# Local attention on one core: GpSimd adds the two rotated parts of q, TensorE turns q in four transposes, and the work in a slot stands in a new order

## The chip, the cores and the metric

The program runs on one core of one Trainium2 chip. The metric is the device time of one execution in microseconds (us). TensorE (PE in the profile) multiplies matrices, VectorE (DVE) and ScalarE (ACT) read its results out of PSUM, GpSimd (POOL) works on SBUF.

## The reference

The program computes four blocks one after the other on 16 sequences of 256 tokens with 128 features: a linear attention, a local transformer of two layers, a causal attention and a mixture of experts. Only the attention part of the two local layers is touched by the change:

```python
h = shift_token(x)
qkv = h @ wqkv
q, k, v = jnp.split(qkv, 3, axis=-1)        # 8 heads of 64
q = l2norm(q) * qs
k = l2norm(k) * ksc
q, k = rotary_xpos(q, k)                    # q*cos*scale + rotate_half(q)*sin*scale
o = local_attention(q, k, v)                # windows of 64, softmax over masked scores
x = x + o @ wo
```

## The kernel before

The local attention treats one sequence after the other, `s` from 0 to 15, in each of two layers. A sequence has two tiles `j` of 128 tokens and four pairs of heads `c`. The attention of one pair is one **slot**; so four slots (c = 0, 1, 2, 3) make the period of one sequence. While sequence `s` is attended to, the projections, norms and rotations of sequence `s + 1` are prepared in the same slots. Each engine runs its part `slot(l, s, u, c, past, ahead)` in the order in which it is written, and waits on semaphores only. The order of work is therefore written out by hand, once for each engine. `ahead` is true for s = 0 to 14.

What a slot holds on TensorE: `score` (four score matrices a head pair, L604), `weigh` (weights times v of two slots earlier, L626), `turn` (transposes of the weights of one slot earlier, L613), and one or two of `values` (v, L571), `project` (q and k of one tile, L566), `project_o` (L594), `turn_q` (L578) and `turn_k` (L586).

The preparation of a tile goes through all engines:

- `project` on TensorE fills the bank of q and the bank of k.
- `square` (ScalarE), `sum_squares` (VectorE, L836 and L838) and `roots` (ScalarE, L722 and L723) make the factors of the norm.
- `rotate_q` (VectorE, L846 and L848) writes two parts, `rot_q[j][:, 0]` (q times cos) and `rot_q[j][:, 1]` (swapped halves times sin). q is not scaled by its norm here. TensorE transposes both parts into the same place in PSUM and so adds them: eight transposes for a tile.
- `scale_k` (VectorE, L843) writes the single buffer `k_unit`; `rotate_k` (GpSimd) makes the two parts of k (L508, L510) and adds them (L513); TensorE transposes the sum, four transposes for a tile.
- `take_q` (ScalarE, L727) and `take_k` (VectorE, L853) copy the transposed tiles to SBUF.

All of `turn_q`, `turn_k`, `values` and `project_o` go through one PSUM bank, `R_BANK`. Its uses follow each other as q1, k1, v0, q0, v1, k0, y (the digit is the tile, y is `project_o`); each waits until the one before has been read.

GpSimd has three things to do in the slots: `normalise` (two multiplications of the weights by the inverse sum, L519), `rotate_k`, and in slot 3 `shift`, which writes the shifted input of sequence `s + 2` (L498, L501). TensorE's `turn` waits for `normalise`, `project` for `shift` (tile 0), `turn_k` for `rotate_k`. VectorE's part in a slot begins with `invert` (the reciprocal that `normalise` waits for) and `mask` (L862, four operations that read the scores).

Before the slots of a layer stands `prologue`, which prepares both tiles of sequence 0 with nothing beside it.

Of the kernel before, what the change touches and what calls it, by code (L numbers as in the profile page):

```python
# [10 lines left out]
ALU = mybir.AluOpType  # L11
AX = mybir.AxisListType.X

P = 128
# [366 lines left out]
def local_transformer(nc, M, dram):  # L381

    ctx = ExitStack()
    with ctx:
# [37 lines left out]
        scored, neg_ready, exped, inv_ready, weights_ready = (sem("b_" + s) for s in ("scored", "neg_ready", "exped", "inv_ready", "weights_ready"))  # L422
        turned_a, turned_b, a_read, b_read, pv_made, o_read = (sem("b_" + s) for s in ("turned_a", "turned_b", "a_read", "b_read", "pv_made", "o_read"))
        own_squares, own_ln, own_rot = (sem("b_own_" + s) for s in ("squares", "ln", "rot"))
        spare = sem("b_spare")
        c_w_steps = sem("b_c_w_steps")
        wo_loaded, ffn_loaded = sem("b_wo_loaded"), sem("b_ffn_loaded")
# [55 lines left out]

        @block.gpsimd
        def _(pool):
            for s in (h_ready, k_rotated, weights_ready):
                pool.sem_inc(s, C)
            for u in range(2):
                nc.gpsimd.memset(h_fea[u][:, :], 0.0).then_inc(tables_ready, 1)
# [15 lines left out]
            def rotate_k(l, s, j):  # L505
# [6 lines left out]
                own_p.link(last)  # L512
                nc.gpsimd.tensor_tensor(rot_k[j][:, 0, :], rot_k[j][:, 0, :], rot_k[j][:, 1, :], ALU.add).then_inc(k_rotated, 1)  # L513

            def normalise(l, s, c):
                pool.wait_ge(inv_ready, C + pair_of(l, s, c) + 1)
                for j, (a, b) in enumerate(KEYS):
                    w = prob[c % 2][:, :, a:b]
                    nc.gpsimd.tensor_tensor(w, w, inv_sum[c % 2][:, :, j:j + 1].broadcast_to([P, 2, b - a]), ALU.mult).then_inc(weights_ready, 1)  # L519

            def prologue(l):
                shift(l, 0, 0, None)
                shift(l, 1, 1, None)
                for j in range(TILES):
                    rotate_k(l, 0, j)

            def slot(l, s, u, c, past, ahead):
                if c == 3 and ahead:
                    shift(l, s + 2, u, r_place(l, s, "v1"))
                if c or past:  # L530
                    b, _, k = earlier(s, u, c, 1)
                    normalise(l, b, k)
                if c in (1, 2) and ahead:
                    rotate_k(l, s + 1, c - 1)

            def drain(l, s, u):
                normalise(l, s, PAIRS - 1)
# [16 lines left out]
        def _(pe):  # L554
# [16 lines left out]
                mm(bank(R_BANK), h_fea[u][:, j * P:(j + 1) * P], M.b_wqkv[:, l, 2 * INNER:3 * INNER], start=True, stop=True).then_inc(r_filled, 1)  # L571

            def turn_q(l, s, j, place):
                pe.wait_ge(q_rotated, C + tile(l, s, j) + 1)
                pe.wait_ge(r_read, C + place)
                for c in range(CH):
                    for w in range(2):
                        last = mm(bank(R_BANK)[:, c * P:(c + 1) * P], rot_q[j][:, w, c * P:(c + 1) * P], M.ident[:, :], is_transpose=True,  # L578
                                  start=(w == 0), stop=(w == 1))
                last.then_inc(r_filled, 1)  # L580

            def turn_k(l, s, j, place):
# [54 lines left out]
            def slot(l, s, u, c, past, ahead):  # L637
                at = lambda use: r_place(l, s + 1 if c == 3 else s, use, ahead)
                score(l, s, u, c, at("v0") if c == 0 else None)
                if c == 0:  # L640
                    values(u, l, 0, at("v0"))
                if c == 1:
                    values(u, l, 1, at("v1"))
                if c == 2 and past:
                    project_o(l, s - 1, 1 - u, at("y"))
                if c == 3 and ahead is not None:
                    turn_q(l, s + 1, 1, at("q1"))
                if c > 1 or past:
                    b, v, k = earlier(s, u, c, 2)
                    weigh(l, b, v, k, at("v1") if c == 2 else None)  # L650
                if c == 1 and ahead:
                    project(l, s + 1, 1 - u, 1)
                if c == 3 and ahead:
                    project(l, s + 2, u, 0)
                if c == 3 and ahead is not None:
                    turn_k(l, s + 1, 1, at("k1"))
                if c or past:
                    b, _, k = earlier(s, u, c, 1)
                    turn(l, b, k)
                if c == 0 and ahead:  # L660
                    turn_q(l, s + 1, 0, at("q0"))
                if c == 1 and ahead:
                    turn_k(l, s + 1, 0, at("k0"))

# [42 lines left out]
        def _(act):  # L707
# [17 lines left out]
            def take_q(u, j, place):  # L725
                act.wait_ge(r_filled, C + place + 1)
                a(q_fea[u][:, :, j * P:(j + 1) * P], bank(R_BANK).rearrange("p (c n) -> p c n", c=CH), ACT.Copy).then_inc(r_read, 1)  # L727

            def take_values(u, j, place):
                act.wait_ge(r_filled, C + place + 1)  # L730
                a(v_tok[u][:, j, :], bank(R_BANK), ACT.Copy).then_inc(r_read, 1)
# [20 lines left out]
            def prologue(l):  # L752
                for j in range(TILES):
                    square(l, 0, j)
                    roots(l, 0, 0, j)
                    take_q(0, j, r_before(l, f"q{j}"))
                square(l, 1, 0)

            def slot(l, s, u, c, past, ahead):
                at = lambda use: r_place(l, s + 1 if c == 3 else s, use, ahead)  # L760
                if c == 0:
                    take_values(u, 0, at("v0"))
                if c == 1:
                    take_values(u, 1, at("v1"))
                if c == 2 and ahead:
                    roots(l, s + 1, 1 - u, 1)
                if c == 3 and ahead is not None:
                    take_q(1 - u, 1, at("q1"))
                exponents(l, s, c)
                if c == 0 and ahead:  # L770
                    roots(l, s + 1, 1 - u, 0)
                if c == 1 and ahead:
                    square(l, s + 1, 1)
                if c or past:
                    b, _, k = earlier(s, u, c, 1)
                    take_turned(l, b, k)
                if c == 3 and ahead:
                    square(l, s + 2, 0)
                if c == 0 and ahead:
                    take_q(1 - u, 0, at("q0"))  # L780
                if c > 1 or past:
                    b, v, k = earlier(s, u, c, 2)
                    take_o(l, b, v, k)
# [34 lines left out]
        def _(dve):  # L818
# [62 lines left out]
            def prologue(l):  # L881
                for j in range(TILES):
                    sum_squares(l, 0, j)
                    scale_k(l, 0, 0, j)
                    rotate_q(l, 0, j)
                    take_k(0, j, r_before(l, f"k{j}"))

            def slot(l, s, u, c, past, ahead):
                at = lambda use: r_place(l, s + 1 if c == 3 else s, use, ahead)
                if c == 2 and ahead:  # L890
                    take_k(1 - u, 0, at("k0"))
                if c or past:
                    b, _, k = earlier(s, u, c, 1)
                    invert(l, b, k)
                mask(l, s, u, c)
                if c == 0 and ahead:
                    sum_squares(l, s + 1, 0)
                    rotate_q(l, s + 1, 0)
                    scale_k(l, s + 1, 1 - u, 0)
                if c == 2 and ahead:  # L900
                    scale_k(l, s + 1, 1 - u, 1)
                    rotate_q(l, s + 1, 1)
# [2 lines left out]
                if c or past:  # L905
                    b, _, k = earlier(s, u, c, 1)
                    take_turned(l, b, k)
                if c == 1 and ahead:
                    sum_squares(l, s + 1, 1)
                if c == 2 and past:  # L910
# [1017 lines left out]
```

## Time and profile before

| | |
|---|---|
| median of 3 runs | 2322.62 us (2316.07 to 2325.77) |
| the profiled execution | 2328.03 us |
| its span | 2326.2 us |
| mean granted clock of TensorE | 0.941 |
| busy over the span | PE 1962.3 us, DVE 1303.9 us, ACT 1102.5 us, POOL 774.1 us |

In a timeline, each row has a start, a duration until the last result is there, and in brackets the time that the engine was idle before it and what ended that; consecutive matmuls overlap by less than 0.1 us.

### The profile page before, as it was taken

The numbers are of one execution on the slowest core, as the hardware profiler recorded it, in microseconds if no ns is written. First come the engines' busy times: TensorE is split into PE (matmuls) and PEld (weight loads), VectorE is DVE, ScalarE is ACT, GpSimd is POOL, SyncE is SP. The second block draws the span as 40 slices with busy tenths as digits, with TensorE's granted clock in tenths as the row PEclk, the third lists the DMA queues.
The fourth block names the chain that finished last, engine by engine and source line by source line (L and its number), as shares of the span: only waits on it lengthen the run. The fifth ranks groups of instructions, "written<-read, shape, count | busy, mean of one in ns | idle before, by whom it ended". The sixth has DMA issues, their size and how long they took to land. (4 is left out here: it accounts for less than half of the span.)

```text
span 2326.2 us, 43486 instructions
## 1 busy us (share of the span) xinstructions
PE 1962.3 (84%) x12450; PEld 1399.3 (60%) x12450; DVE 1303.9 (56%) x4660; ACT 1102.5 (47%) x3479; POOL 774.1 (33%) x985
## 2 busy tenths in 40 slices
PE   3765788888897788888898999998989889999997
PEld 2553455555533455555534677776767679898887
DVE  4775566666433566666434666666666655444444
ACT  2442465556542565565543656565666634121111
POOL 0001555655401455556501433343434400000140
PEclk8776899999998899999999999999999999999999
DMA  3000000000000000000001000000000000000000
GB/s 107 27 27 23 1 1 0 0 0 0 1 5 10 0 0 0 0 0 0 0 0 74 2 1 0 0 0 0 0 0 0 1 1 1 1 5 5 5 5 18
DMA packets 15408, 18.62 MB, mean 8 GB/s; under 512 B 1776, under 2 KB 13680, under 8 KB 14832
## 3 DMA queue, kind: packets, MB, share of 16 engines
q1 hardware_dynamic: 15344, 17.86, 2.3%
q8 instruction: 28, 0.46, 0.1%
q14 instruction: 36, 0.29, 0.0%
HBM read 15.76 MB, written 2.10 MB: 8 GB/s over the span
## 5 line engine op out<-in xcount | busy, mean ns | idle before, releaser
L1022 POOL TENSOR_TENSOR c_prob<-c_prob,c_inv_sum 128x256 f32<-128x256 f32 (+1 forms) x256 | 206.5, 828 | 360.3 <-DVE c_inv_sum L1307 360.3
L1215 ACT ACTIVATE c_prob<-c_prob,c_neg 128x128 f32<-128x128 f32 (+1 forms) x512 | 226.7, 444 | 127.4 <-DVE c_neg L1316 127.4
L519 POOL TENSOR_TENSOR b_prob<-b_prob,b_inv_sum 128x256 f32<-128x256 f32 (+1 forms) x256 | 179.0, 721 | 317.9 <-DVE b_inv_sum L869 310.7
L740 ACT ACTIVATE b_prob<-b_prob,b_neg 128x128 f32<-128x128 f32 (+1 forms) x512 | 211.6, 417 | 16.5 <-DVE b_neg L862 16.5
L1316 DVE CUSTOM_DVE_ANT_0 c_prob<-banks,mask_c 128x128 f32<-128x128 f32 (+1 forms) x512 | 152.1, 354 | 93.8 <-PE banks L1083 93.8
L862 DVE CUSTOM_DVE_ANT_0 b_prob<-banks,d_w,b_root 128x128 f32<-128x128 f32 (+1 forms) x512 | 165.3, 379 | 66.4 <-PE banks L604 63.3
L1540 PEld LDWEIGHTS banks<-d_w,d_hid 128*128 128x128 f32 x1536 | 177.9, 192 | 3.3
L1540 PE MATMUL banks<-d_w,d_hid 128*128 128x128 f32 x1536 | 178.2, 275 | 0.0
L1587 ACT ACTIVATE d_hid<-banks 128x512 f32<-128x512 f32 x96 | 57.2, 598 | 232.6 <-PE banks L1473 232.2
L566 PE MATMUL banks<-b_wqkv,b_h 128*128 x256 | 134.6, 651 | 31.8 <-POOL b_h L501 31.8
L578 PE MATMUL banks<-ident,b_rot 128*128 128x128 f32 x512 | 74.8, 293 | 81.8 <-DVE b_rot L848 74.0
L875 DVE COPY b_prob_t<-banks 128x384 f32<-128x384 f32 x128 | 71.2, 556 | 120.8 <-PE banks L613 120.0
L1083 PE MATMUL banks<-c_qk 64*128 64x128 f32 (+1 forms) x1024 | 119.1, 351 | 12.6 <-DVE c_qk L1301 11.9
L1301 DVE COPY c_qk<-banks 128x512 f32<-128x512 f32 x128 | 88.4, 691 | 67.8 <-PE banks L1067 67.8
L578 PEld LDWEIGHTS banks<-ident,b_rot 128*128 128x128 f32 x512 | 59.1, 149 | 105.0 <-issue 89.0
L613 PE MATMUL banks<-ident,b_prob 128*128 128x128 f32 x768 | 109.9, 280 | 11.6 <-POOL b_prob L519 11.6
L1471 PE MATMUL banks<-d_x_lo,d_w_hi 128*128 128x512 f32 x256 | 107.7, 421 | 9.5 <-DVE d_hid L1702 3.7
L626 PE MATMUL banks<-b_prob_t,b_v 128*64 128x256 f32 (+1 forms) x1024 | 114.0, 344 | 1.5 <-ACT b_o_fea L750 1.3
L626 PEld LDWEIGHTS banks<-b_prob_t,b_v 128*64 128x64 f32 x1024 | 63.5, 138 | 83.1 <-issue 63.2
L604 PE MATMUL banks<-b_k_fea,b_q_fea 64*128 64x128 f32 (+1 forms) x1024 | 107.5, 329 | 6.2 <-DVE b_k_fea L853 6.2
L746 ACT ACTIVATE b_prob_t<-banks 128x384 f32<-128x384 f32 x128 | 62.6, 489 | 103.5 <-PE banks L613 103.3
L1092 PE MATMUL banks<-ident,c_prob 128*128 128x128 f32 x768 | 108.7, 279 | 2.9 <-POOL c_prob L1022 2.9
(252 smaller groups left out, 4667.3 us busy)
## 6 DMA issues: line engine op xcount, KB each, us to landing
d_w<-in_d_w SPq DMA_DIRECT2D x2, 2048.0 KB, 10.4
x_fea<-in_x_fea SPq DMA_DIRECT2D x16, 128.0 KB, 2.3
x_tok<-in_x SPq DMA_DIRECT2D x16, 128.0 KB, 2.2
b_wqkv<-in_b_wqkv SPq DMA_DIRECT2D x1, 1536.0 KB, 8.0
d_w<-in_c_w SPq DMA_DIRECT2D x1, 1536.0 KB, 11.3
out_x<-b_wo SPq DMA_DIRECT2D x4, 256.0 KB, 2.2
out_x<-a_wkv SPq DMA_DIRECT2D x4, 256.0 KB, 2.3
b_w<-in_b_w SPq DMA_DIRECT2D x2, 341.0 KB, 3.5
```

The costliest lines, as they stand in the source:

```text
L519: nc.gpsimd.tensor_tensor(w, w, inv_sum[c % 2][:, :, j:j + 1].broadcast_to([P, 2, b - a]), ALU.mult).then_inc(weights_ready, 1)
L566: last = mm(bank(Q_BANK + part), h_fea[u][:, j * P:(j + 1) * P], M.b_wqkv[:, l, part * INNER:(part + 1) * INNER], start=True, stop=True)
L578: last = mm(bank(R_BANK)[:, c * P:(c + 1) * P], rot_q[j][:, w, c * P:(c + 1) * P], M.ident[:, :], is_transpose=True, start=(w == 0), stop= ...
L613: last = nc.tensor.transpose(bank(b)[:, t * P:(t + 1) * P], prob[c % 2][:, h, t * P:(t + 1) * P], M.ident[:, :])
L626: last = mm(bank(PV)[h * LO_D:(h + 1) * LO_D, at], v_tok[u][:, j, g * LO_D:(g + 1) * LO_D], prob_t[c % 2][:, h, weights], start=(j == 0), ...
L740: a(w, w, ACT.Exp, bias=neg[c % 2][:, k:k + 1], scale=-1.0, accum_out=row_sum[c % 2][:, h, j:j + 1]).then_inc(exped, 1)
L862: v.tensor_tensor_reduce(prob[c % 2][:, h, lo:hi], bank(SCORES + h)[:, a:b], M.mask_b[:, a:b], root[u][:, j, 2 * c + h:2 * c + h + 1], 3e3 ...
L1022: nc.gpsimd.tensor_tensor(w, w, inv_sum[c % 2][:, :, j:j + 1].broadcast_to([P, 2, b - a]), ALU.mult).then_inc(S["weights_ready"], 1)
L1083: last = mm(bank(SCORES + h)[:, at], qk[c % 2][rows, 0, queries], qk[c % 2][rows, 1, 0:keys], start=True, stop=True)
L1215: a(w, w, ACT.Exp, bias=neg[c % 2][:, k:k + 1], scale=-1.0, accum_out=row_sum[c % 2][:, h, j:j + 1]).then_inc(S["exped"], 1)
L1316: v.tensor_tensor_reduce(prob[c % 2][:, h, lo:hi], bank(SCORES + h)[:, lo:hi], M.mask_c[:, lo:hi], -1.0, 3e38, ALU.add, ALU.min, neg[c % 2 ...
L1540: last = mm(bank(4 + e % 2)[:, t * P:(t + 1) * P], hid[e % 2][:, k, t * P:(t + 1) * P], M.d_w2[:, e, k, :], start=(k == 0), stop=(k == KF ...
```

## The change

Semaphore `q_summed` is new. GpSimd has a new step `sum_q`, which waits for `rotate_q` and adds the two parts of q in place; `turn_q` waits for it and makes four transposes instead of eight. The copy of k's tile 0 out of PSUM goes from VectorE to ScalarE. The rest is order:

- GpSimd: `rotate_k` of tile 0 stays in slot 1; `rotate_k` of tile 1 goes from slot 2 to slot 3, behind `shift` and ahead of `normalise`. `sum_q` of tile 0 stands last in slot 0, that of tile 1 last in slot 2.
- TensorE: `turn_q` of tile 0 goes from the end of slot 0 to slot 1 behind `score`; `values` of tile 1 goes behind `weigh` in slot 1; in slot 3 `turn_k` of tile 1 stands ahead of `project`.
- ScalarE: follows the same order of bank reads; `take_k` of tile 0 stands first in slot 2.
- VectorE: in slot 0 `rotate_q` stands ahead of `sum_squares`, and `scale_k` behind `take_turned`.

```diff
@@ gpsimd
+            def sum_q(l, s, j):
+                pool.wait_ge(q_rotated, C + tile(l, s, j) + 1)
+                nc.gpsimd.tensor_tensor(rot_q[j][:, 0, :], rot_q[j][:, 0, :], rot_q[j][:, 1, :], ALU.add).then_inc(q_summed, 1)
...
                 for j in range(TILES):
                     rotate_k(l, 0, j)
+                    sum_q(l, 0, j)
...
                 if c == 3 and ahead:
                     shift(l, s + 2, u, r_place(l, s, "v1"))
+                if c == 3 and ahead is not None:
+                    rotate_k(l, s + 1, 1)
                 if c or past:
                     b, _, k = earlier(s, u, c, 1)
                     normalise(l, b, k)
-                if c in (1, 2) and ahead:
-                    rotate_k(l, s + 1, c - 1)
+                if c == 0 and ahead:
+                    sum_q(l, s + 1, 0)
+                if c == 1 and ahead:
+                    rotate_k(l, s + 1, 0)
+                if c == 2 and ahead:
+                    sum_q(l, s + 1, 1)
@@ tensor
             def turn_q(l, s, j, place):
-                pe.wait_ge(q_rotated, C + tile(l, s, j) + 1)
+                pe.wait_ge(q_summed, C + tile(l, s, j) + 1)
                 pe.wait_ge(r_read, C + place)
                 for c in range(CH):
-                    for w in range(2):
-                        last = mm(bank(R_BANK)[:, c * P:(c + 1) * P], rot_q[j][:, w, c * P:(c + 1) * P], M.ident[:, :], is_transpose=True,
-                                  start=(w == 0), stop=(w == 1))
+                    last = nc.tensor.transpose(bank(R_BANK)[:, c * P:(c + 1) * P], rot_q[j][:, 0, c * P:(c + 1) * P], M.ident[:, :])
...
-                if c == 1:
-                    values(u, l, 1, at("v1"))
+                if c == 1 and ahead:
+                    turn_q(l, s + 1, 0, at("q0"))
...
+                if c == 1:
+                    values(u, l, 1, at("v1"))
                 if c == 1 and ahead:
                     project(l, s + 1, 1 - u, 1)
+                if c == 3 and ahead is not None:
+                    turn_k(l, s + 1, 1, at("k1"))
                 if c == 3 and ahead:
                     project(l, s + 2, u, 0)
-                if c == 3 and ahead is not None:
-                    turn_k(l, s + 1, 1, at("k1"))
...
-                if c == 0 and ahead:
-                    turn_q(l, s + 1, 0, at("q0"))
@@ scalar, prologue
                     take_q(0, j, r_before(l, f"q{j}"))
+                    if j == 0:
+                        take_k(0, 0, r_before(l, "k0"))
@@ scalar
+                if c == 1 and ahead:
+                    take_q(1 - u, 0, at("q0"))
                 if c == 2 and ahead:
+                    take_k(1 - u, 0, at("k0"))
                     roots(l, s + 1, 1 - u, 1)
@@ vector
-                if c == 2 and ahead:
-                    take_k(1 - u, 0, at("k0"))
...
                 if c == 0 and ahead:
+                    dve.wait_ge(squared, C + tile(l, s + 1, 0) + 1)
+                    rotate_q(l, s + 1, 0)
                     sum_squares(l, s + 1, 0)
-                    rotate_q(l, s + 1, 0)
-                    scale_k(l, s + 1, 1 - u, 0)
...
                     take_turned(l, b, k)
+                if c == 0 and ahead:
+                    scale_k(l, s + 1, 1 - u, 0)
```

The first place is GpSimd at the turn from slot 2 to slot 3, inside the loop. Before, `rotate_k` of tile 1 (L508 to L513) closes slot 2, and `shift` (L495 to L502) opens slot 3; `normalise` follows:

```order
L508 TENSOR_TENSOR b_rot<-b_k_unit,b_tables 128x512
L510 TENSOR_TENSOR b_rot<-b_k_unit,b_tables 128x8x32 x2
L53 REGISTER_ALU
L513 TENSOR_TENSOR b_rot<-b_rot 128x512
L495 ISA
L496 ISA
L498 ISA
L498 COPY b_h<-xb 64x256
L499 REGISTER_ALU
L501 ISA
L501 COPY b_h<-xb 64x255
L502 REGISTER_ALU
```

In the changed kernel slot 2 closes with the second half of `normalise` (L524) and `sum_q` (L518), `shift` is L496 to L503, and `rotate_k` is L509 to L514:

```order
L524 TENSOR_TENSOR b_prob<-b_prob,b_inv_sum 128x2x192
L518 TENSOR_TENSOR b_rot<-b_rot 128x512
L496 ISA
L497 ISA
L499 ISA
L499 COPY b_h<-xb 64x256
L500 REGISTER_ALU
L502 ISA
L502 COPY b_h<-xb 64x255
L503 REGISTER_ALU
L509 TENSOR_TENSOR b_rot<-b_k_unit,b_tables 128x512
L511 TENSOR_TENSOR b_rot<-b_k_unit,b_tables 128x8x32 x2
```

`rotate_k` of tile 1 now stands behind the addition of q and behind `shift`.

The second place is TensorE in slot 3, behind `score`. Before: `turn_q` (L578), `weigh` (L626), `project` (L566), `turn_k` (L586), `turn` (L613):

```order
L578 MATMUL banks<-ident,b_rot 128x128 x8
L621 REGISTER_ALU
L626 MATMUL banks<-b_prob_t,b_v 64x256 x2
L626 MATMUL banks<-b_prob_t,b_v 64x128 x2
L562 ISA
L563 REGISTER_ALU
L566 MATMUL banks<-b_wqkv,b_h 128x512 x2
L584 REGISTER_ALU
L586 MATMUL banks<-ident,b_rot 128x128 x4
L609 ISA
L613 MATMUL banks<-ident,b_prob 128x128 x6
```

In the changed kernel these are L589, L636, L578, L596 and L623:

```order
L589 MATMUL banks<-ident,b_rot 128x128 x4
L631 REGISTER_ALU
L636 MATMUL banks<-b_prob_t,b_v 64x256 x2
L636 MATMUL banks<-b_prob_t,b_v 64x128 x2
L594 REGISTER_ALU
L596 MATMUL banks<-ident,b_rot 128x128 x4
L574 ISA
L575 REGISTER_ALU
L578 MATMUL banks<-b_wqkv,b_h 128x512 x2
L619 ISA
L623 MATMUL banks<-ident,b_prob 128x128 x6
```

`turn_k` now stands ahead of `project`, and `turn_q` has four transposes.

## Rows read from the trace of the kernel before

**Rows 1.** Windows: stretch, its length, busy us of each engine, then the granted clock (PEclk).

```profile
252.00:254.00 2.00, 2.00 (x4) 0.84 (x3) 1.31 (x8) 0.00 (x0) 2.00 (x3) 0.50 0.00 0
...
340.00:380.00 40.00, 33.30 (x207) 20.13 (x208) 23.65 (x83) 24.52 (x84) 22.36 (x29) 1.00 0.00 0
```

**Rows 2.** Timeline of TensorE, one period: start us, us, operation, count, [idle before, releaser].

```profile
306.93 0.82 PE L604 MATMUL banks<-b_k_fea,b_q_fea 64*128 64x128 f32 x8
308.64 1.99 PE L594 MATMUL banks<-b_o_fea,b_wo 128*128 128x256 f32 x8 [0.90 <-DVE b_k_fea L853]
310.56 0.87 PE L626 MATMUL banks<-b_prob_t,b_v 128*64 128x256 f32 x8
311.37 0.88 PE L613 MATMUL banks<-ident,b_prob 128*128 128x128 f32 x6
...
313.51 1.10 PE L578 MATMUL banks<-ident,b_rot 128*128 128x128 f32 x8 [0.52 <-DVE xb L879]
...
315.89 1.95 PE L566 MATMUL banks<-b_wqkv,b_h 128*128 x4 [0.48 <-POOL b_h L501]
317.68 0.60 PE L586 MATMUL banks<-ident,b_rot 128*128 128x128 f32 x4
...
319.15 0.82 PE L604 MATMUL banks<-b_k_fea,b_q_fea 64*128 64x128 f32 x8 [0.22 <-DVE b_k_fea L853]
...
324.29 1.09 PE L578 MATMUL banks<-ident,b_rot 128*128 128x128 f32 x8 [1.66 <-DVE b_rot L848]
...
331.45 0.82 PE L604 MATMUL banks<-b_k_fea,b_q_fea 64*128 64x128 f32 x8
```

**Rows 3.** Timeline of VectorE in the same period, the work on q and k.

```profile
309.78 0.69 DVE L843 TENSOR_TENSOR b_k_unit<-banks,b_root 128x512 f32<-128x512 f32 x1
...
310.98 0.75 DVE L848 TENSOR_TENSOR b_rot<-banks,b_tables 128x256 f32<-128x256 f32 x2
...
320.26 0.35 DVE L862 CUSTOM_DVE_ANT_0 b_prob<-banks,d_w,b_root 128x128 f32<-128x128 f32 x1 [0.56 <-PE banks L604]
...
321.49 1.21 DVE L836 TENSOR_REDUCE b_ss<-b_sq 128x16 f32<-128x1024 f32 x1
```

**Rows 4.** Timeline of GpSimd in the same period.

```profile
310.65 1.29 POOL L508 TENSOR_TENSOR b_rot<-b_k_unit,b_tables 128x512 f32<-128x512 f32 x1 [0.51 <-DVE b_k_unit L843]
...
313.39 1.27 POOL L513 TENSOR_TENSOR b_rot<-b_rot 128x512 f32<-128x512 f32 x1
314.61 0.39 POOL L498 COPY b_h<-xb 64x256 f32 x1
...
315.92 1.40 POOL L519 TENSOR_TENSOR b_prob<-b_prob,b_inv_sum 128x256 f32<-128x256 f32 x2 [0.27 <-POOL b_h L501]
```

**Rows 5.** Timeline of all engines in the prologue of the first layer.

```profile
222.21 0.17 DVE L838 TENSOR_SCALAR b_ss<-b_ss 128x16 f32<-128x16 f32 x1
...
223.00 0.69 DVE L843 TENSOR_TENSOR b_k_unit<-banks,b_root 128x512 f32<-128x512 f32 x1 [0.62 <-ACT b_root L723]
...
226.69 1.26 POOL L513 TENSOR_TENSOR b_rot<-b_rot 128x512 f32<-128x512 f32 x1
227.10 0.60 ACT L727 ACTIVATE b_q_fea<-banks 128x512 f32<-128x512 f32 x1 [4.21 <-PE banks L578]
...
228.09 1.11 PE L586 MATMUL banks<-ident,b_rot 128*128 128x128 f32 x4 [1.03 <-POOL b_rot L513]
...
228.99 3.62 PE L566 MATMUL banks<-b_wqkv,b_h 128*128 x4
```

**Rows 6.** Timeline of TensorE in the first slots of the first layer.

```profile
249.83 1.09 PE L578 MATMUL banks<-ident,b_rot 128*128 128x128 f32 x8 [3.26 <-DVE b_rot L848]
...
254.00 2.08 PE L566 MATMUL banks<-b_wqkv,b_h 128*128 x4
...
261.09 1.46 PE L613 MATMUL banks<-ident,b_prob 128*128 128x128 f32 x6 [2.37 <-POOL b_prob L519]
...
265.23 0.87 PE L626 MATMUL banks<-b_prob_t,b_v 128*64 128x256 f32 x8
```

More of the change, by code:

```diff
@@ L424, in local_transformer @@
         own_squares, own_ln, own_rot = (sem("b_own_" + s) for s in ("squares", "ln", "rot"))
+        q_summed = sem("b_q_summed")
         spare = sem("b_spare")
@@ L485, in _ @@
         def _(pool):
-            for s in (h_ready, k_rotated, weights_ready):
+            for s in (h_ready, k_rotated, q_summed, weights_ready):
                 pool.sem_inc(s, C)
@@ L727, in take_q, with take_k @@
                 a(q_fea[u][:, :, j * P:(j + 1) * P], bank(R_BANK).rearrange("p (c n) -> p c n", c=CH), ACT.Copy).then_inc(r_read, 1)
+            def take_k(u, j, place):
+                act.wait_ge(r_filled, C + place + 1)
+                a(k_fea[u][:, :, j * P:(j + 1) * P], bank(R_BANK).rearrange("p (c n) -> p c n", c=CH), ACT.Copy).then_inc(r_read, 1)
             def take_values(u, j, place):
@@ L762, in slot @@
                     take_values(u, 0, at("v0"))
-                if c == 1:
-                    take_values(u, 1, at("v1"))
+                if c == 1 and ahead:
+                    take_q(1 - u, 0, at("q0"))
                 if c == 2 and ahead:
+                    take_k(1 - u, 0, at("k0"))
                     roots(l, s + 1, 1 - u, 1)
@@ L771, in slot @@
                     roots(l, s + 1, 1 - u, 0)
+                if c == 1:
+                    take_values(u, 1, at("v1"))
                 if c == 1 and ahead:
@@ L778, in slot @@
                     square(l, s + 2, 0)
-                if c == 0 and ahead:
-                    take_q(1 - u, 0, at("q0"))
                 if c > 1 or past:
@@ L885, in prologue @@
                     rotate_q(l, 0, j)
-                    take_k(0, j, r_before(l, f"k{j}"))
+                    if j == 1:
+                        take_k(0, 1, r_before(l, "k1"))
             def slot(l, s, u, c, past, ahead):
                 at = lambda use: r_place(l, s + 1 if c == 3 else s, use, ahead)
-                if c == 2 and ahead:
-                    take_k(1 - u, 0, at("k0"))
                 if c or past:
```

## The prediction

> **What bounds it now.** I read the windows of the local attention first: over 40 us inside the loop TensorE is busy for 33.3 us, VectorE for 23.7, ScalarE for 24.5, GpSimd for 22.4, at a granted clock of 1.00 [rows 1]. TensorE is the fullest engine, but 6.7 us in 40 it is not at work. The timeline says what it waits for. One period, from `score` of slot 2 at 306.93 to the next such `score` at 331.45, is 24.52 us [rows 2]. Idle in it: 0.90 us until `take_k` of tile 0, 0.52 until the residual, 0.48 until `shift`, 0.22 until `take_k` of tile 1, 1.66 until `rotate_q` of tile 0 [rows 2]. So TensorE's own work sets most of the pace, and a chain through the other engines the rest. Whether the change pays is therefore a question of which semaphore ends last in each slot of the new order, and I walk one period of it, with the durations of the rows. In a sum a matmul group counts with its duration less 0.07 us, by which it overlaps the next one (310.56 to 311.37 is 0.81 us for a duration of 0.87 [rows 2]).
>
> **What is taken away.** The eight transposes of a q tile took 1.03 us and become four; four take 0.53 us (L586, 0.60 less 0.07 [rows 2]). That is 0.5 us a tile, 1.0 us a period, 32 us for 64 tiles, if nothing else sets the pace. `take_k` of tile 0 on ScalarE, first in its slot, takes away the 0.90 us wait of `project_o`. The wait for `shift` goes too, since `project` moves behind `turn_k`.
>
> **What is added.** `sum_q` has the shape of L513, 128x512 plus 128x512 in SBUF: 1.27 us [rows 4]. 64 of them are 81 us of GpSimd, some 2.5 us a period, for which it has room as a whole (22.4 of 40 us). What counts is where it stands.
>
> **Slots 2 and 3 in the new order.** Zero is the start of `score` in slot 2.
> - The scores are there after 0.82 us, and `mask` starts 0.29 us later (319.15 + 0.82 = 319.97, `mask` at 320.26 [rows 2, 3]). `mask` holds VectorE for 1.23 us (320.26 to 321.49 [rows 3]): 2.34.
> - `scale_k` and `rotate_q` of tile 1 follow: from 309.78 to 310.98 + 0.75 = 311.73 is 1.95 us [rows 3]: q is rotated at 4.3.
> - GpSimd, which stands waiting at `sum_q`: 0.1 + 1.27, done at 5.65. Only then comes `shift`, 314.61 to 315.92, 1.31 us [rows 4]: 6.95. Only then `rotate_k` of tile 1, from 310.65 to 313.39 + 1.27 = 314.66, 4.01 us [rows 4]: **k is rotated at 10.95**. Its input `k_unit` lies ready from 3.0 on; before, `rotate_k` took it up at once.
> - TensorE meanwhile: `score` 0.75, `project_o` 1.92, `weigh` 0.80, `turn` 0.80 [rows 2] end slot 2 at 4.3; `score` of slot 3 ends at 5.0; `turn_q` waits for `sum_q` until 5.7 and ends at 6.3; `weigh` ends at 7.1. Then `turn_k` waits for 10.95 + 0.1: **a new idle time of 3.95 us**. Behind it in TensorE's queue stand `project`, `turn` and the `score` of slot 0, and with this score all of `mask` and the exponents. `turn_k` 0.53, `project` 1.8, `turn` 0.80: slot 0 starts at 14.2.
>
> Before, this stretch took 319.15 - 306.93 = 12.2 us [rows 2]. k was ready no earlier (`turn_k` ran at 317.68, which is 10.75), but `project` lay ahead of it and filled the time. So the two slots get 2.0 us longer.
>
> **Slots 0 and 1.** Zero is `score` of slot 0. VectorE: 2.34 to the end of `mask`, `rotate_q` 1.26 (1.95 less the 0.69 of `scale_k`): 3.6. `sum_squares` 1.25 + 0.17 [rows 3, 5]: 5.0. `roots` and the start of `scale_k` 0.62 [rows 5]: 5.6, `scale_k` 0.6, `invert` and hand-over 0.25: 6.5. GpSimd: `normalise` 1.35 [rows 4], `rotate_k` of tile 0 4.01: 11.85. `turn_k` 0.1 + 0.53: slot 2 starts at 12.5. `turn_q` of tile 0 waits on this way too (q rotated at 3.6, summed at 4.95, against 3.4 at which TensorE gets there), but the chain through `rotate_k` ends last. Before it was 331.45 - 319.15 = 12.3. So what the removed wait for `rotate_q` and the shorter transposes give is taken back here: +0.2.
>
> The new period is 14.2 + 12.5 = 26.7 us, 2.2 more. 15 sequences of a layer prepare a next one, 30 periods: **+66 us**. The uncertainty is a step or two of hand-over in each half, 0.4 us either way: 1.8 to 2.6 us, or 54 to 78.
>
> **The prologue.** Nothing covers it. In GpSimd's order `sum_q` stands behind `rotate_k`, which ends at 226.69 + 1.26 = 227.95 [rows 5]: q is summed at 229.3. Then four transposes at the low clock (1.11, as L586), `take_q` 0.60, `turn_k` 1.1 less the overlap, and `project` can start at about 232.0 instead of 228.99 [rows 5]. 3.0 us, twice a layer, four times: **+12 us**.
>
> **The clock.** The row shows: after an idle time of 3.26 us ahead of `turn_q` the granted clock fell, and from 252 to 254 us it is 0.50, the lower level of 1.2 GHz, and after an idle time of 2.37 us the six transposes of `turn` take 1.46 us instead of 0.88 [rows 1, 6, 2]. With the waits of the loop, 1.66 us at most, it stays at 1.00. The new wait of 3.95 us is longer than either of the two that brought it down. What it then costs: from 261.09 to 265.23, 4.14 us, TensorE did `turn`, `score` and `turn_q`, which are 0.80 + 0.75 + 1.03 = 2.6 us at full clock [rows 2, 6]: 1.6 us lost. In the new order `turn_k`, `project`, `turn` and `score` lie right behind the wait and on the path, 3.9 us of work, so such a loss isn't hidden. Bounds: nothing if the clock stays, 3.9 us if all four pieces run at half. A low stretch that begins within the wait is partly spent idle, so I take a little less than the row, 1.4 us: **+42 us**.
>
> The Trainium skill ("TensorE: Matmul & The Clock Gate", section "Why this matters for your kernels") advises against long idle gaps between bursts of matmuls, since one returns the engine to its low clock. By that rule the clock falls in each period, and with the row's 1.6 us the sum would be 48 us on top; by the steady loop's rows alone, where no wait brings it down, it would be nothing. The trace sides with the page for waits of 2.4 us and more.
>
> **The sum.** Against the profiled execution's 2328.0: 66 + 12 + 42 = +120, 2448 us. The median of the runs before lies 5.4 us under that execution, so I expect a median of **2443 us**, 5.2% slower.
>
> **The rivals.**
> - *The wait comes, the clock stays.* For it: nothing in the trace shows how the clock takes a wait amid a loop that is else dense. Against it: two waits shorter than this one. 2322.6 + 66 + 12 = 2401 us. Chance 0.2; the forecast itself has 0.66.
> - *Faster.* TensorE's work is the bound: then the period is 24.5 less 1.0 for the transposes, and less 0.9 for `take_k`, if no wait replaces it. The place where it is decided is `rotate_k` of tile 1: it would have to end by 7.1, when `weigh` ends, not at 10.95; it pays from about 8.9 on, 2.0 us before my time. For it: the fullest engine loses work. Against it: three steps of GpSimd stand in a row, 6.6 us, behind a rotation that can't start before `mask`. 30 times 1.0 is 2293 us, with take_k's 0.9 too 2266. Chance 0.06.
> - *Nothing comes of it.* The walk is 2 us too long in a period, because GpSimd gets to tile 1 earlier, and the transposes' gain meets the wait: within 12 us of 2323. Chance 0.03.
> - *Worse.* The low clock makes the next wait longer too (`turn_q` in slot 1), or holds for all the 3.9 us: 2322.6 + 78 + 117 = 2518 us. Chance 0.05.
>
> **The numbers.** A change under 0.5%, some 12 us, is about what a measurement of this kernel can't tell from none. Faster 0.06, same 0.03, slower 0.91. The range reaches down to the case with a steady clock and its short walk (2322.6 + 54 + 12 less a few = 2380) and up to a fall with 2.4 us lost in each period and the long walk (2322.6 + 78 + 12 + 72 = 2485), which leaves out the faster and the equal case and the worst. The likeliest case alone: 2415 to 2475.
>
> **What the profile would show.** Right: idle time of TensorE ahead of L596 in slot 3 that GpSimd's L514 ends, close to 4 us, 30 times; L578 directly behind it; a period of 27 to 28.5 us; a granted clock under 1.00 in the loop; on GpSimd L518, `shift` and L509 to L514 without a gap. The wait of `project_o` is gone. Wrong: `turn_k` of tile 1 waits under 2 us, or the long wait stands elsewhere; or the windows of the loop show 1.00 throughout, which leaves the 66 and 12 us alone.

## The result and the profile after

The changed kernel takes 2464.83 us (median of 4 runs, 2459.88 to 2468.18) against 2323.05 us before: a ratio of 1.061, with a 95% interval of 1.058 to 1.064. It is 142 us slower, inside the stated range, and 22 us above the value forecast. The profiled execution took 2464.51 us, its span is 2462.7 us, and the mean granted clock over it is 0.911 instead of 0.941.

The first line is from the page: busy time of each engine, share of the span, instructions.

```profile
PE 1989.9 (81%) x12194; PEld 1403.2 (57%) x12194; DVE 1289.6 (52%) x4628; ACT 1120.8 (46%) x3511; POOL 851.1 (35%) x1049
```

TensorE has 256 matmuls fewer and is busy 28 us longer: part of its work runs at the low clock. GpSimd's 77 us more are the 64 sums, near enough.

TensorE's timeline of one period, from `score` of slot 2 at 350.15 to the next at 378.31. The lines of the changed kernel are L614 `score`, L604 `project_o`, L589 `turn_q`, L596 `turn_k`, L578 `project`, L623 `turn`, L636 `weigh`:

```profile
350.15 0.82 PE L614 MATMUL banks<-b_k_fea,b_q_fea 64*128 64x128 f32 x8
...
354.43 0.82 PE L614 MATMUL banks<-b_k_fea,b_q_fea 64*128 64x128 f32 x8
355.90 0.65 PE L589 MATMUL banks<-ident,b_rot 128*128 128x128 f32 x4 [0.65 <-POOL b_rot L518]
...
361.07 0.65 PE L596 MATMUL banks<-ident,b_rot 128*128 128x128 f32 x4 [3.71 <-POOL b_rot L514]
361.55 3.55 PE L578 MATMUL banks<-b_wqkv,b_h 128*128 x4
...
365.72 0.82 PE L614 MATMUL banks<-b_k_fea,b_q_fea 64*128 64x128 f32 x8
...
377.72 0.65 PE L596 MATMUL banks<-ident,b_rot 128*128 128x128 f32 x4 [1.22 <-POOL b_rot L514]
378.31 0.82 PE L614 MATMUL banks<-b_k_fea,b_q_fea 64*128 64x128 f32 x8
```

These answer to [rows 2]. The wait of `project_o` (0.90 us before) is gone, as is that of `project` for `shift`. In their place `turn_k` of tile 1 (361.07) waits 3.71 us for L514, the last step of `rotate_k`. Behind it `project` takes 3.55 us instead of 1.9. In slots 0 and 1 `turn_q` of tile 0 waits 0.93, `weigh` 0.67 and `turn_k` of tile 0 1.22 us. In one period of four `project_o` still waits 0.42 us for `take_k`; which one, the clock will show below.

GpSimd in the same period, against [rows 4]; L518 is `sum_q`, L499 and L502 are `shift`, L509 to L514 `rotate_k`:

```profile
354.45 1.27 POOL L518 TENSOR_TENSOR b_rot<-b_rot 128x512 f32<-128x512 f32 x1 [2.48 <-DVE b_rot L865]
355.65 0.39 POOL L499 COPY b_h<-xb 64x256 f32 x1
356.30 0.40 POOL L502 COPY b_h<-xb 64x255 f32 x1 [0.25 <-POOL b_h L499]
356.98 1.26 POOL L509 TENSOR_TENSOR b_rot<-b_k_unit,b_tables 128x512 f32<-128x512 f32 x1 [0.28 <-POOL b_h L502]
...
359.68 1.26 POOL L514 TENSOR_TENSOR b_rot<-b_rot 128x512 f32<-128x512 f32 x1
```

Sum, shift and rotation stand in a row, with no gap but the hand-overs of `shift`; k is ready at 360.94, 10.8 us after `score` of slot 2. The input of `rotate_k` had been there since about 353.1, and for 1.3 us of the time since then GpSimd stood idle at `sum_q`, waiting for q.

The windows show the clock, once around this wait and over 40 us (columns as in [rows 1]):

```profile
360.00:362.00 2.00, 0.93 (x5) 0.77 (x6) 0.24 (x1) 0.00 (x0) 2.00 (x3) 0.90 0.00 0
362.00:364.00 2.00, 2.00 (x3) 0.67 (x2) 0.45 (x1) 0.00 (x0) 0.29 (x1) 0.50 0.00 0
...
340.00:380.00 40.00, 29.99 (x184) 18.22 (x179) 22.83 (x79) 23.66 (x81) 24.33 (x29) 0.96 0.00 0
```

It falls to 0.50, which is 1.2 GHz, within 1 us behind the end of the wait (361.07), and over the whole 40 us the mean is 0.96. The period before this one was caught worse:

```profile
319.78 0.82 PE L614 MATMUL banks<-b_k_fea,b_q_fea 64*128 64x128 f32 x8
...
324.56 0.82 PE L614 MATMUL banks<-b_k_fea,b_q_fea 64*128 64x128 f32 x8
...
331.69 1.11 PE L596 MATMUL banks<-ident,b_rot 128*128 128x128 f32 x4 [3.86 <-POOL b_rot L514]
332.60 3.62 PE L578 MATMUL banks<-b_wqkv,b_h 128*128 x4
336.01 1.49 PE L623 MATMUL banks<-ident,b_prob 128*128 128x128 f32 x6
337.43 0.94 PE L614 MATMUL banks<-b_k_fea,b_q_fea 64*128 64x128 f32 x8
```

Here the clock was low already when `turn_k` began (1.11 us instead of 0.65), and all of `turn_k`, `project` and `turn` ran at half speed. From `score` of slot 3 to that of slot 0 this period takes 12.87 us, the next 11.29.

In one period of four the clock falls a second time, in slot 1, where no wait is long. This is just ahead of the period above; L583 is `values`:

```profile
313.47 1.24 PE L636 MATMUL banks<-b_prob_t,b_v 128*64 128x256 f32 x8 [0.68 <-ACT b_o_fea L764]
314.64 2.07 PE L583 MATMUL banks<-b_wqkv,b_h 128*128 x2
```

`values` takes 2.07 us instead of 1.13. Ahead of it stand two waits, 0.94 us and 0.68 us, with only the four transposes of `turn_q` between them. This fall makes the next `take_k` late, and that is where `project_o` waits. The prediction had no term for it.

### The profile page after: what moved, and what is told of

It reads as the page before. It is cut to its first block and busy times, and to the rows that moved or that the text cites. A ratio compares the mean times of both kernels' runs of the same rounds, so it can differ in the third digit from the quotient of the medians.

```text
span 2462.7 us, 43055 instructions
## 1 busy us (share of the span) xinstructions
PE 1989.9 (81%) x12194; PEld 1403.2 (57%) x12194; DVE 1289.6 (52%) x4628; ACT 1120.8 (46%) x3511; POOL 851.1 (35%) x1049
## 5 line engine op out<-in xcount | busy, mean ns | idle before, releaser
L524 POOL TENSOR_TENSOR b_prob<-b_prob,b_inv_sum 128x256 f32<-128x256 f32 (+1 forms) x256 | 178.8, 719 | 253.0 <-DVE b_inv_sum L886 253.0
L578 PE MATMUL banks<-b_wqkv,b_h 128*128 x256 | 176.1, 827 | 11.3 <-POOL b_h L502 11.3
L596 PE MATMUL banks<-ident,b_rot 128*128 128x128 f32 x256 | 53.9, 347 | 138.8 <-POOL b_rot L514 136.1
L623 PEld LDWEIGHTS banks<-ident,b_prob 128*128 128x128 f32 x768 | 96.7, 153 | 66.2 <-issue 59.6
L636 PE MATMUL banks<-b_prob_t,b_v 128*64 128x256 f32 (+1 forms) x1024 | 117.5, 352 | 20.8 <-ACT b_o_fea L764 20.6
L623 PE MATMUL banks<-ident,b_prob 128*128 128x128 f32 x768 | 119.4, 296 | 9.6 <-POOL b_prob L524 9.6
L518 POOL TENSOR_TENSOR b_rot<-b_rot 128x512 f32<-128x512 f32 x64 | 81.0, 1266 | 132.2 <-DVE b_rot L865 132.2
L596 PEld LDWEIGHTS banks<-ident,b_rot 128*128 128x128 f32 x256 | 35.0, 172 | 153.0 <-issue 148.7
L589 PE MATMUL banks<-ident,b_rot 128*128 128x128 f32 x256 | 44.0, 297 | 91.5 <-POOL b_rot L518 91.5
L636 PEld LDWEIGHTS banks<-b_prob_t,b_v 128*64 128x64 f32 x1024 | 67.6, 141 | 86.9 <-issue 44.7
```

The lines of the kernel that those rows point to most:

```text
L578: last = mm(bank(Q_BANK + part), h_fea[u][:, j * P:(j + 1) * P], M.b_wqkv[:, l, part * INNER:(part + 1) * INNER], start=True, stop=True)
L596: last = nc.tensor.transpose(bank(R_BANK)[:, c * P:(c + 1) * P], rot_k[j][:, 0, c * P:(c + 1) * P], M.ident[:, :])
L623: last = nc.tensor.transpose(bank(b)[:, t * P:(t + 1) * P], prob[c % 2][:, h, t * P:(t + 1) * P], M.ident[:, :])
L636: last = mm(bank(PV)[h * LO_D:(h + 1) * LO_D, at], v_tok[u][:, j, g * LO_D:(g + 1) * LO_D], prob_t[c % 2][:, h, weights], start=(j == 0), ...
```

## The experiments

All times stand against runs of the kernel before on the same chip, 2322.06 us for the first four and 2323.77 us for the other three. The periods named are the distances between the `score` starts of slot 2 in TensorE's timeline. The last three runs were on another chip than the first four, so a few microseconds between the two groups say little.

### TensorE kept busy in the new wait (e1_filler)

```diff
+            def fill(l, s):
+                pe.wait_ge(neg_ready, C + 4 * pair_of(l, s, 3) + 4)
+                for _ in range(12):
+                    mm(bank(SCORES)[:, 3 * P:4 * P], M.ident[:, :], M.ident[:, :], start=True, stop=True)
...
                 if c == 3 and ahead is not None:
+                    fill(l, s)
                     turn_k(l, s + 1, 1, at("k1"))
```

> The changed kernel with twelve plain matmuls of the identity (128x128) on TensorE in slot 3, behind weigh and ahead of turn_k of tile 1, into columns of a score bank that nothing else uses; their result is read by nobody. They fill some 3.0 us of the 3.7 to 3.9 us wait for rotate_k and change no other step. Theory (the wait costs 2.2 us a period, and the low clock that follows it 2.3 us more): the granted clock stays at 1.00 in the loop, the period falls from 29.0 to 26.7 us, the time from 2465 to about 2400 us. Rival (the clock's fall is spent in waits that are there anyway, and the whole loss is waiting): the clock stays up too, but the time stays at 2465 us. Second rival (more work on TensorE is more time): 12 x 0.25 us x 30 = 90 us more, 2555 us.

2405.96 us, ratio 1.035 (1.033 to 1.038): 59 us faster than the changed kernel, by matmuls that compute nothing. TensorE's timeline; L595 is the filler, L601 `turn_k`:

```profile
323.78 2.95 PE L595 MATMUL banks<-ident 128*128 128x128 f32 x24
327.73 0.65 PE L601 MATMUL banks<-ident,b_rot 128*128 128x128 f32 x4 [1.00 <-POOL b_rot L514]
328.22 1.88 PE L578 MATMUL banks<-b_wqkv,b_h 128*128 x4
...
330.68 0.82 PE L619 MATMUL banks<-b_k_fea,b_q_fea 64*128 64x128 f32 x8
```

The filler (its twelve matmuls are 24 records) takes 2.95 us, `turn_k` waits only 1.00 us more, and `project` has its full-clock duration. k is ready when it was. The window of the loop:

```profile
340.00:380.00 40.00, 33.72 (x234) 23.15 (x233) 22.72 (x81) 22.55 (x76) 25.64 (x32) 1.00 0.00 0
```

Most periods are 26.5 to 26.7 us, the 26.7 of the walk; a few of 27.5 remain (five of 26), in or right behind a fall of the clock in slot 1. Both rivals fall: the low clock was on the path, and this added work isn't.

### project ahead of turn_k again (e2_project_first)

```diff
-                if c == 3 and ahead is not None:
-                    turn_k(l, s + 1, 1, at("k1"))
                 if c == 3 and ahead:
                     project(l, s + 2, u, 0)
+                if c == 3 and ahead is not None:
+                    turn_k(l, s + 1, 1, at("k1"))
```

> The changed kernel with one exchange undone: in slot 3 TensorE does project ahead of turn_k of tile 1 again, as before the change. GpSimd's order and its sum stay. Theory: k of tile 1 is ready at the same time, about 10.9 us after score of slot 2, but 1.8 us of project lie in front, so turn_k waits about 2.1 us and slot 0 starts 1.8 us earlier: a period of 24.9 us if the clock stays up (2347 us), of up to 27 us if a wait of 2.1 us brings it down as one of 2.4 us did (2410 us). Rival (what costs is GpSimd's added work of 1.27 us a tile, wherever TensorE's steps stand): no change, 2465 us.

2397.26 us, ratio 1.032 (1.030 to 1.034).

```profile
348.48 1.98 PE L578 MATMUL banks<-b_wqkv,b_h 128*128 x4
352.27 0.65 PE L596 MATMUL banks<-ident,b_rot 128*128 128x128 f32 x4 [1.80 <-POOL b_rot L514]
353.55 0.87 PE L623 MATMUL banks<-ident,b_prob 128*128 128x128 f32 x6 [0.63 <-POOL b_prob L524]
354.35 1.42 PE L614 MATMUL banks<-b_k_fea,b_q_fea 64*128 64x128 f32 x8
355.71 2.07 PE L583 MATMUL banks<-b_wqkv,b_h 128*128 x2
```

The wait is 1.80 to 1.95 us, a little under the 2.1 worked out, and behind it the clock falls in most periods (here L614 takes 1.42 us and L583 2.07 us instead of 0.82 and 1.13). The mean period is 26.5 us and not 24.9, but the clock is only the smaller half of that. The period that starts at 367.54 has the granted clock at 1.00 throughout and still takes 25.75 us. The expectation had left out that `turn` now follows `turn_k` at once and waits 0.63 us for `normalise` (353.55), which GpSimd does behind `rotate_k`. GpSimd's work is the same as in the changed kernel: where TensorE's steps stand is worth 68 us, clock included.

### The new order without the sum (e3_order_only)

```diff
             def turn_q(l, s, j, place):
-                pe.wait_ge(q_summed, C + tile(l, s, j) + 1)
+                pe.wait_ge(q_rotated, C + tile(l, s, j) + 1)
                 pe.wait_ge(r_read, C + place)
                 for c in range(CH):
-                    last = nc.tensor.transpose(bank(R_BANK)[:, c * P:(c + 1) * P], rot_q[j][:, 0, c * P:(c + 1) * P], M.ident[:, :])
+                    for w in range(2):
+                        last = mm(bank(R_BANK)[:, c * P:(c + 1) * P], rot_q[j][:, w, c * P:(c + 1) * P], M.ident[:, :], is_transpose=True,
+                                  start=(w == 0), stop=(w == 1))
...
-                if c == 0 and ahead:
-                    sum_q(l, s + 1, 0)
...
-                if c == 2 and ahead:
-                    sum_q(l, s + 1, 1)
```

The sum in the prologue is left out as well.

> The changed kernel without sum_q: the new order on all engines, but eight transposes a tile as before, and nothing between rotate_q and turn_q. Theory: in slot 2 GpSimd is free when k_unit of tile 1 is ready (3.1 us after score), shift is done by then, so rotate_k ends at 7.1 us instead of 10.9, and turn_k doesn't wait. Slot 0 starts at 10.6 us instead of 14.2, the other half stays at 12.5: a period of 23.1 us, clock at 1.00, prologue as before the change; 2323 - 1.4 x 30 = 2280 us. Rival (the new order of rotate_k behind shift is at fault, the sum is hidden): about 2400 us or more. Second rival (VectorE's rotate_q ahead of sum_squares is at fault): the half of slots 0 and 1 stays long, and the time stays above 2323 us.

2273.92 us, ratio 0.980 (0.978 to 0.982): **2% faster than the kernel before** (the interval lies on both sides of 2%, and well clear of none), 191 us faster than the changed one. GpSimd first, then TensorE:

```profile
323.92 1.40 POOL L524 TENSOR_TENSOR b_prob<-b_prob,b_inv_sum 128x256 f32<-128x256 f32 x2 [1.14 <-DVE b_inv_sum L883]
...
326.64 1.28 POOL L509 TENSOR_TENSOR b_rot<-b_k_unit,b_tables 128x512 f32<-128x512 f32 x1 [0.35 <-DVE b_k_unit L857]
...
329.36 1.27 POOL L514 TENSOR_TENSOR b_rot<-b_rot 128x512 f32<-128x512 f32 x1
```

```profile
323.49 0.82 PE L611 MATMUL banks<-b_k_fea,b_q_fea 64*128 64x128 f32 x8
...
328.83 1.09 PE L585 MATMUL banks<-ident,b_rot 128*128 128x128 f32 x8 [0.23 <-DVE xb L893]
...
330.76 0.65 PE L593 MATMUL banks<-ident,b_rot 128*128 128x128 f32 x4
...
333.72 0.82 PE L611 MATMUL banks<-b_k_fea,b_q_fea 64*128 64x128 f32 x8
...
340.17 0.87 PE L633 MATMUL banks<-b_prob_t,b_v 128*64 128x256 f32 x8 [1.20 <-ACT b_o_fea L761]
...
345.69 0.65 PE L593 MATMUL banks<-ident,b_rot 128*128 128x128 f32 x4 [1.23 <-POOL b_rot L514]
346.28 0.82 PE L611 MATMUL banks<-b_k_fea,b_q_fea 64*128 64x128 f32 x8
```

`shift`, which stands between `normalise` (323.92) and `rotate_k` (326.64), now fills GpSimd's wait for `k_unit`. `rotate_k` ends at 330.6, 7.1 us after `score`, and `turn_k` (330.76) follows `weigh` at once. `rotate_k` starts 3.15 us after `score`, in the changed kernel 6.83. The 3.7 us between are 1.15 of waiting for q, 1.2 of the sum, and 1.3 of `shift`, which is no longer done while GpSimd waits. Slots 2 and 3 take 10.23 us against 12.2 before and 15.5 to 17.6 in the changed kernel; slots 0 and 1 stay at 12.56. The period is 22.8 us, and the clock stays at 1.00.

### The sum alone in the old order (e4_sum_only)

```diff
@@ kernel before, gpsimd slot
                     normalise(l, b, k)
+                if c in (0, 2) and ahead:
+                    sum_q(l, s + 1, c // 2)
                 if c in (1, 2) and ahead:
                     rotate_k(l, s + 1, c - 1)
```

The prologue has `sum_q` behind `rotate_k`, and `turn_q` is that of the changed kernel.

> The kernel before with the other part alone: sum_q on GpSimd (last in slot 0; in slot 2 between normalise and rotate_k; in the prologue behind rotate_k) and four transposes instead of eight; the order of everything else as before. Theory: in slot 2 the sum pushes rotate_k and with it shift back by 2.8 us, and project waits for shift, 3.9 us; turn_q of tile 0 at the end of slot 0 ends 0.8 us later. 3.6 us a period and 2.3 us for the clock that falls, 12 us for the prologue: about 2510 us, 2443 us if the clock stays. Rival (the sum pays by itself, and only the new order spoils it): at or below 2323 us.

2518.76 us, ratio 1.088 (1.082 to 1.093): slower than the changed kernel.

```profile
338.79 2.87 PE L574 MATMUL banks<-b_wqkv,b_h 128*128 x4 [3.25 <-POOL b_h L502]
...
349.93 1.11 PE L585 MATMUL banks<-ident,b_rot 128*128 128x128 f32 x4 [3.00 <-POOL b_rot L518]
```

`project` (338.79) waits 3.25 us for `shift`, which the sum has pushed back, and `turn_q` of tile 0 3.00 us for the sum. The period is 30.7 us. The sum is the costly part by itself, and the new order takes some of it back. The four kernels make a square: the sum costs 197 us in the old order and 191 us in the new one, and the order gains 48 us without the sum and 54 us with it.

### The sum for tile 0 alone (e5_sum_tile0)

Against e3_order_only, `sum_q` stands last in slot 0, and `turn_q` of tile 0 makes four transposes in the slots:

```diff
                 if c == 1 and ahead:
-                    turn_q(l, s + 1, 0, at("q0"))
+                    turn_q(l, s + 1, 0, at("q0"), l * (SEQ - 1) + s)
...
+                if c == 0 and ahead:
+                    sum_q(l, s + 1, 0)
```

> The new order without the sum for tile 1 and without it in the prologue: sum_q of tile 0 alone stays, last in slot 0, with four transposes for that tile. Theory: what costs is the place of the sum, not that it runs on GpSimd. In slot 0 GpSimd has 3 us to spare ahead of rotate_k of tile 0, so the chain to turn_k of tile 0 isn't touched; and TensorE, which waits 1.2 us for that rotate_k, gains nothing by 0.5 us less work. Period 22.8 us as in the order alone, 2274 us within 8. Rival (each sum costs its 1.27 us): 2274 + 38 = 2312 us. Second rival (the transposes' gain shows): 2259 us.

2281.38 us, ratio 0.982 (0.981 to 0.984), within the 8 us but on the slow side of them. The periods are 22.8 to 23.1 us, with one of 24.2 or 24.4 among about every five, right behind a fall in slot 1; the 40 us windows that hold such a fall show 0.96, the others 1.00. So the chain isn't touched by this sum, and nearly all of the loss in the loop is again the clock. It falls here where no wait of the loop is over 1.23 us: in slot 1, behind waits of 0.94 and 0.68 us with four transposes between them, as in the changed kernel.

### Four transposes for nothing (e6_four_free)

```diff
@@ against e3_order_only
                 for c in range(CH):
-                    for w in range(2):
-                        last = mm(bank(R_BANK)[:, c * P:(c + 1) * P], rot_q[j][:, w, c * P:(c + 1) * P], M.ident[:, :], is_transpose=True,
-                                  start=(w == 0), stop=(w == 1))
+                    last = nc.tensor.transpose(bank(R_BANK)[:, c * P:(c + 1) * P], rot_q[j][:, 0, c * P:(c + 1) * P], M.ident[:, :])
```

> The new order without sum_q and with four transposes a tile: only the part of q times cos is transposed, the part times sin is left out of q. This is what the four transposes would give if the sum cost nothing. Theory: in slots 2 and 3 TensorE's own work is the bound, so tile 1 gives 0.5 us a period; in slots 0 and 1 the wait for rotate_k of tile 0 takes the other 0.5 us. 15 us of 2274: 2259 us. Rival (all 64 tiles pay): 2274 - 32 = 2242 us. Second rival (none does): 2274 us.

2287.92 us, ratio 0.985 (0.984 to 0.987): not 15 us faster than e3_order_only but 14 us slower, with less work on TensorE and none more anywhere. All three expectations fall. L591 is `turn_k`, L631 `weigh`, L584 `turn_q`, L578 `values`:

```profile
334.46 0.65 PE L591 MATMUL banks<-ident,b_rot 128*128 128x128 f32 x4 [0.48 <-POOL b_rot L514]
...
341.58 0.66 PE L584 MATMUL banks<-ident,b_rot 128*128 128x128 f32 x4
343.87 1.21 PE L631 MATMUL banks<-b_prob_t,b_v 128*64 128x256 f32 x8 [1.63 <-ACT b_o_fea L759]
345.01 2.08 PE L578 MATMUL banks<-b_wqkv,b_h 128*128 x2
```

```profile
344.00:346.00 2.00, 2.00 (x9) 1.04 (x9) 1.03 (x8) 1.87 (x9) 2.00 (x3) 0.56 0.00 0
```

In slot 3 `turn_k` (334.46) now waits 0.48 us for `rotate_k`, so tile 1 gains nothing either: e3_order_only had GpSimd and TensorE end together there. The undisturbed periods are 22.8 us, as with eight transposes. What the transposes had filled is now idle: ahead of `weigh` 1.63 us instead of 1.20. After such a wait the clock falls in 3 of 26 periods (1.21 us for `weigh`, 2.08 for `values`). The period with the fall is hardly longer (22.99 us here), since TensorE would have waited for `rotate_k` anyway. The next one takes 24.2 to 24.3 us at full clock: `turn` was late, VectorE's steps behind it too, and in slots 2 and 3 `project_o` waits 0.42 us and `turn_k` 1.40. The first slots of a layer lose too: the first `score` of slot 2 with a `project_o` behind it starts at 281.50 instead of 277.85. Not all of the 14 us lie in the part that was edited. From the first `project` to the first matmul of the causal attention (1207.50 in this trace, 1196.53 in that of e3_order_only) the time is 993.1 us against 982.8, 10 us more; it is 992.8 us in e5_sum_tile0. The rest stands in stages that no edit touches, and took 1070.2 to 1078.1 us in the nine traces. The four transposes saved nothing in this order, even free of charge.

### Tile 0 earlier (e7_best)

```diff
@@ against e3_order_only, vector slot
                     invert(l, b, k)
+                if c == 1 and ahead:
+                    rotate_q(l, s + 1, 0)
                 mask(l, s, u, c)
                 if c == 0 and ahead:
-                    dve.wait_ge(squared, C + tile(l, s + 1, 0) + 1)
-                    rotate_q(l, s + 1, 0)
                     sum_squares(l, s + 1, 0)
@@ tensor slot, the bank's uses now q1, k1, v0, v1, q0, k0, y; ScalarE's reads follow
+                if c == 1:
+                    values(u, l, 1, at("v1"))
...
                     weigh(l, b, v, k, at("v1") if c == 2 else None)
-                if c == 1:
-                    values(u, l, 1, at("v1"))
+                if c == 1 and ahead:
+                    turn_q(l, s + 1, 0, at("q0"))
```

> The new order without sum_q, with three further steps moved for tile 0: VectorE does sum_squares right behind mask in slot 0 and rotate_q only in slot 1 behind invert, so that scale_k and with it rotate_k on GpSimd start 1.3 us earlier; TensorE does values of tile 1 right behind score in slot 1 and turn_q behind weigh, since q comes later; ScalarE's reads and the places of the shared bank follow. Theory: the chain that ends the half of slots 0 and 1 is mask, rotate_q, sum_squares, roots, scale_k, normalise, rotate_k; without rotate_q it is 1.2 us shorter, TensorE's wait for rotate_k shrinks and the period goes from 22.8 to 21.6 us: 2274 - 36 = 2238 us. Rival (TensorE waits for the later q instead): 2274 us or slower.

2258.61 us, ratio 0.973 (0.972 to 0.975): the fastest of all, 2.7% under the kernel before.

```profile
301.28 0.82 PE L611 MATMUL banks<-b_k_fea,b_q_fea 64*128 64x128 f32 x8
...
309.12 0.65 PE L593 MATMUL banks<-ident,b_rot 128*128 128x128 f32 x4 [0.61 <-POOL b_rot L514]
...
312.07 0.82 PE L611 MATMUL banks<-b_k_fea,b_q_fea 64*128 64x128 f32 x8
...
323.03 0.65 PE L593 MATMUL banks<-ident,b_rot 128*128 128x128 f32 x4 [0.73 <-POOL b_rot L514]
323.61 0.66 PE L611 MATMUL banks<-b_k_fea,b_q_fea 64*128 64x128 f32 x6
```

Slots 0 and 1 take 11.54 us instead of 12.56, as the theory had it but for 0.2 us. Slots 2 and 3 take 10.79 instead of 10.23, since `turn_k` of tile 1 (309.12) waits 0.61 us for a `rotate_k` that ends later. The trace shows why. On VectorE `take_turned`, `sum_squares` of tile 1 and `invert` stand between `turn` of slot 1 and the work of slot 2; `score` now comes earlier, but they don't, and `invert` starts 0.66 us behind it instead of 0.17. On GpSimd `normalise`, `shift` and `rotate_k` follow in a row and are all late by that half microsecond. The period is 22.3 us, not 21.6.

## Why the prediction was right

**Slots 2 and 3.** The walk had slot 3 begin at 4.3, `turn_q` at 5.7, `turn_k` at 11.05 with 3.95 us of idle time. The profile has 4.28 (354.43), 5.75 (355.90) and 10.92 (361.07), with 3.71. One sentence of the prediction misreads the kernel before: k was not "ready no earlier" there. By [rows 4] `rotate_k` ended at 314.66, 7.7 us after `score`; `turn_k` ran at 10.75 only because TensorE came to it then, behind a `project` that itself waited for `shift`. The change made k 3.1 us later. The sum doesn't suffer from it, since the walk takes the new time of k, 10.95, from GpSimd's own steps. e3_order_only shows the cause by taking the sum out of the row of three steps: the wait goes. e2_project_first shows the other half of it: what TensorE has in front of `turn_k` decides how much of GpSimd's lateness is felt.

**Slots 0 and 1.** Forecast 12.5 us, measured 12.58 to 12.81. That the chain through `rotate_q`, `sum_squares`, `scale_k` and `rotate_k` ends it is borne out by e7_best, where the half gets 1.0 us shorter without `rotate_q` in it, and by e5_sum_tile0, where the sum doesn't lengthen it.

**The period at full clock.** Forecast 26.7 us; with the clock held up by the filler it is 26.5 to 26.7 where nothing falls, which is 59 to 65 us in 30 periods against the 66. The term is right.

**The prologue.** Forecast 3.0 us a tile. `project` to `project` of the first tile, where the kernel before took 228.99 - 216.01 = 12.98 us, is here:

```profile
214.80 3.69 PE L578 MATMUL banks<-b_wqkv,b_h 128*128 x4 [8.56 <-POOL b_h L502]
227.99 1.11 PE L589 MATMUL banks<-ident,b_rot 128*128 128x128 f32 x4 [9.50 <-POOL b_rot L518]
...
230.69 3.62 PE L578 MATMUL banks<-b_wqkv,b_h 128*128 x4
```

15.89 us, 2.9 more; the second tile has 3.0 more (246.34 - 230.69 = 15.65 against 241.61 - 228.99 = 12.62). The 12 us are right.

**The clock.** Its direction was right and its size was not: I took 1.4 us a period, 42 us. Four consecutive periods of the changed kernel take 28.05, 29.46, 30.37 and 28.17 us, a mean of 29.0, and repeat so through the layer. Less the 26.65 of the filled kernel that is 2.4 us, 70 us in all, and accounts for the 22 us by which the sum fell short and a little more (66 + 12 + 70 is 148 us, the kernel is 142 us slower). The sign "a period of 27 to 28.5 us" is missed for the same reason: the mean is 29.0. The period at 350 us lost just 1.4 (11.29 us from slot 3 to slot 0 against 9.9 worked out); but in others the clock is down before `turn_k` begins, and then `turn_k`, `project` and `turn` all run at half: from 331.69 to 337.43 they take 5.74 us instead of 3.1, 2.6 us lost. The second fall, in slot 1, is a further part that the term didn't have. I had sized the term by the row after 261.09, a fall in which only 2.6 us of work were in reach, and then took off for an early fall, when an early fall is the costly one. The Trainium skill's rule on idle gaps ("TensorE: Matmul & The Clock Gate", "Why this matters for your kernels") is agreed with by this trace: a wait of 3.7 us is followed by the low clock. The page speaks of gaps longer than 2.37 us, the second wait that the prediction took its term from, and than the waits of e2_project_first, e5_sum_tile0 and e6_four_free. That the clock falls behind those too, only the measurements here say.

**The rivals.** "Faster" named `rotate_k` of tile 1 by 8.9 us as the point from which it pays. In e3_order_only it ends at 7.1 and the kernel is faster, so the point is on the right side; but the price put beside it, the gain of the transposes, was wrong. The 2% come from the order alone, and e6_four_free has shown that taking four of eight transposes away adds nothing.

## What to carry to other kernels

Taking work from the fullest engine pays only where that engine's own work ends last; here it gained nothing even when it was free. One addition of 1.27 us stood at the head of a row of steps whose last one is waited for. GpSimd does its steps in the order written, so it also stood waiting for the addition's input while the next step's lay ready, and k came later than what TensorE had to do meanwhile. Whether the addition would do less harm behind `rotate_k` of tile 1 was not tried. Before moving a step, walk one period with the durations of the trace, slot by slot, for each engine, and ask of every wait what stands behind it in the same queue. And if a change brings a new wait on TensorE in a dense loop, add the clock to its price: it can cost as much as the wait itself.

## What the runs showed of the hardware

- Waits of under two us in a loop can be followed by the low clock as well: behind 1.8 to 1.95 us in most periods of e2_project_first, behind 1.63 us in 3 of 26 periods of e6_four_free, and behind two waits of 0.94 and 0.68 us with four transposes between them in one period of four of the changed kernel and one of about five of e5_sum_tile0. The kernel before waits 1.66 us in each period and its windows show 1.00 throughout. So the length of the longest wait doesn't decide it; what does was not settled.
- e3_order_only and e6_four_free differ on TensorE by eight transposes a period only, and an undisturbed period takes 22.8 us in both. Only the kernel without them has falls in the loop. That speaks for transposes holding the clock up like other matmuls; it isn't proof, since the waits around them grow by what they leave (1.20 to 1.63 us, none to 0.48).
- Useless matmuls in a wait can be worth 59 us (e1_filler).
